# Cross-attention with expert bias: key weights loaded ahead of stores, input sums and first query weights made beside the value projections, output weights renewed within one step

## What was changed

Loads: the weights of the first two query pairs go to buffers of their own (`early_pair`), pair 1 first, then pair 0; the key weights 2 to 5 are loaded between the stores of values 9 to 12, 6 and 7 ahead of the key stores. The batches of x are taken in the order 0, 4, 1, 5, 2, 6, 3, 7, so that sums, high and low parts of x can be made in two column halves `q`, the first of them beside the value projections; the low parts of the first four key weights move from POOL to DVE. Steps: ACT makes `wo_hi` 0 and 1 before `oT_hi` of step 0 and 2 and 3 after it, POOL makes all four `wo_lo` in step 0 (for group 0, DVE makes them before the steps); in a step the row maximum comes before the low part of the probabilities, the rope of a query after it, and the rounding of the coming query weights behind the exponentials. Tail: the last two batches of the router get PSUM banks of their own, and the order of their work is another.

```diff
+X_ORDER = 0, 4, 1, 5, 2, 6, 3, 7
+        early_pair = [at("early_pair0", [RA, W], F32, 198), at("early_pair1", [RA, W], F32, 102)]
-        mixes = [bank_b] * (B - 2) + [score[1], score[0]]
+        mixes = [bank_b] * (B - 2) + [score[1], attnT]
+        logit_bank = [bank_a] * (B - 2) + [score[0], probT]
+        dma_early = [sem(f"dma_early{p}") for p in range(PAIR)]
+        def nth(p):
+            return {0: 1, 1: 0}.get(p, p)
+        def pair_of(p):
+            return early_pair[p] if p < PAIR else ring_a
+        def wait_pair(eng, i, p, g):
+            if p < PAIR:
+                eng.wait_ge(dma_early[p], 16 * RA)
+            else:
+                eng.wait_ge(dma_a[i], 16 * (KV // RA + p - 1) + g * (16 * PAIR))
...
 # SP (loads and stores)
+            load_pair(1, 0)
             for i in range(KB * B):
                 store_v(i)
-                if i in (B + 2, B + 4):
-                    load_wk(RA + (i - B) // 2 - 1)
+                if i == 6:
+                    sp.wait_ge(b_lo, KB * C)
+                    load_pair(0, 0)
+                if i in (9, 10, 11, 12):
+                    load_wk(RA + i - 9)
...
-            for r in range(WK, KV):
-                load_wk(r)
-                for k in (2 * (r - WK) + 2, 2 * (r - WK) + 3):
-                    store_k(k)
-            load_pair(0, 0, first=True)
-            for k in range(KV + 2, KK):
-                store_k(k)
-                if k == 3 * KV // 2:
-                    load_pair(1, 0)
+            sp.wait_ge(x_ps, B)
+            for h in range(2):
+                load_wo(0, h)
+            load_wk(6)
+            store_k(2)
+            load_wk(7)
+            for k in range(3, KK):
+                store_k(k)
+                if k == 7:
+                    load_pair(2, 0)
+                    sp.wait_ge(a_lo, PIECES * PAIR)
+                    for h in range(2, GH):
+                        load_wo(0, h)
...
 # POOL, ahead of the steps
-            for r in range(WK):
-                pool.wait_ge(k_hi, r + 1)
-                pool.tensor_tensor(wk_lo[:, r], chunks(ring_a[:, r % RA, :]), wk_hi[:, r].bitcast(F32),
-                                   ALU.subtract).then_inc(k_lo, 1)
+            sums12(1, 0)
+            lo_w(W0, 1, 0)
+            sum3(1, 0)
+            sum4(1, 0)
+            lo_w(W3, 1, 0)
+            lo_w(W1, 1, 0)
+            lo_w(W2, 1, 0)
+            def sum_x(q):
+                cols = slice(q * 2 * S, (q + 1) * 2 * S)
+                pool.wait_ge(x_copied, (q + 1) * HB)
+                pool.tensor_tensor(x_raw[:, T1, :, cols], x_raw[:, T3, :, cols], x_raw[:, B11, :, cols], ALU.subtract).then_inc(x_summed, 1)
...
+            pool.wait_ge(mask_done, 1)
+            for q in range(2):
+                sum_x(q)
             pool.wait_ge(proj_done, U_V + KB * B)
...
                 rotate((k, 0, 0), half)
-                if k < 8:
-                    sum_x(k)
-                if k == 9:
+                if k == 0:
                     sums12(0, 0)
-                if k == 10:
+                if k == 1:
                     lo_w(W0, 0, 0)
+                if k == 2:
                     sum3(0, 0)
+                    sum4(0, 0)
+                if k == 3:
+                    lo_w(W3, 0, 0)
+                if k == 4:
+                    lo_w(W1, 0, 0)
+                if k == 5:
+                    lo_w(W2, 0, 0)
...
 # POOL, step
-            def step(g, b, lead=True, last=False):
+            def step(g, b, first=False, lead=True, last=False):
                 n = b + g * B
+                if b == 0 and not last:
+                    lo_w(W2, 3, g)
...
-                if b in (0, 1):
-                    lo_wo(g, 2 * b)
-                    lo_wo(g, 2 * b + 1)
+                if b == 0 and not first:
+                    for h in range(GH):
+                        lo_wo(g, h)
...
                     if b in (4, 7):
                         lo_w(W1, p, g)
+                    if b == 4:
                         lo_w(W2, p, g)
...
 # ACT, step
                 hi_p(n, first and b == 0)
-                if lead and not last:
-                    p = 4 if b < 5 else 5
-                    if b in (2, 5):
-                        hi_w(W0, p, g)
-                    if b in (3, 6):
-                        hi_w(W3, p, g)
-                if b == 2:
-                    hi_v(g, 1)
-                if b == 6 and not last:
-                    hi_v(g + 1, 0)
...
+                if b == 2:
+                    hi_v(g, 1)
+                if lead and not last:
+                    p = 4 if b < 4 else 5
+                    if b in (1, 4):
+                        hi_w(W0, p, g)
+                    if b in (2, 5):
+                        hi_w(W3, p, g)
+                    if b in (3, 6):
+                        hi_w(W1, p, g)
+                        hi_w(W2, p, g)
+                if b == 5 and not last:
+                    hi_v(g + 1, 0)
+                if b == 0 and not first:
+                    for h in range(2):
+                        act.wait_ge(o_done, n * GH - GH + h + 1)
+                        hi_wo(g, h)
                 act.wait_ge(pv_done, n + 1)
                 if not (first and b == 0):
                     act.wait_ge(o_done, n * GH)
                 act.activation(oT_hi[:, :], attnT[:, :], ACT.Copy).then_inc(ot_hi, 1)
-                if b == 0:
-                    for h in range(GH):
-                        if not first:
-                            act.wait_ge(o_done, n * GH - GH + h + 1)
+                if b == 0 and not first:
+                    for h in range(2, GH):
                         hi_wo(g, h)
...
 # DVE, ahead of the steps
+            def lo_wk(r):
+                dve.wait_ge(k_hi, r + 1)
+                dve.tensor_tensor(wk_lo[:, r % WK], chunks(ring_a[:, r % RA, :]), wk_hi[:, r % WK].bitcast(F32),
+                                  ALU.subtract).then_inc(k_lo, 1)
+            def lo_x(i, q):
+                cols = slice(q * 2 * S, (q + 1) * 2 * S)
+                dve.wait_ge(x_summed, 4 * (q + 1))
+                dve.wait_ge(xhi_done, 7 * q + i + 1)
+                dve.tensor_tensor(x_lo[:, X_BLOCKS[i], :, cols], x_raw[:, X_BLOCKS[i], :, cols],
+                                  x_hi[:, X_BLOCKS[i], :, cols].bitcast(F32), ALU.subtract).then_inc(xlo_done, 1)
...
-                if 8 <= k < 15:
-                    lo_x((B11, B21, B22, T1, T2, T3, T4)[k - 8], k - 7)
+                if k < 7:
+                    lo_x(k, 0)
+                elif k < 14:
+                    lo_x(k - 7, 1)
...
+            for h in range(GH):
+                dve.wait_ge(b_hi, B_O + h + 1)
+                dve.tensor_tensor(wo_lo[:, h, :], ring_b[:, h, :], wo_hi[:, h, :].bitcast(F32), ALU.subtract).then_inc(b_lo, 1)
             mask_scores(0, 0, 1)
...
 # DVE, step
                 if ahead:
                     mask_scores(b % 2, (b + FIRST) % B, n + FIRST + 1)
...
+                if not last and b == 1:
+                    add_rotated(Q0, g, B, hold[:, 3, :], qT[:, 0, 2, :])
+                if not last and b == 5:
+                    add_rotated(Q0 + 4, g, B, qT[:, 0, 3, :], qT[:, 0, 3, :])
+                if ahead:
+                    row_max(b % 2, n + FIRST + 1)
...
                 lo_p(n, first and b == 0)
-                if ahead:
-                    row_max(b % 2, n + FIRST + 1)
...
                 if not last and b in ROPES:
+                    slot, head, half = ROPES[b]
+                    rope_query(hold[:, slot, :], head, Q0 + b, g, half, 0)
                     rope_query(None, head, Q0 + b, g, half, 1)
...
 # PE, tail
+            def tail(h):
+                if h == 1:
+                    ffn_xT(B - 2)
+                if h == GH - 1:
+                    ffn_logits(B - 2)
+                    ffn_kept(B - 3)
+            output(B - 1, STEPS - 1, False, False, KV - 1, True, tail)
```

More of the change, by code:

```diff
@@ L349, in load_pair @@
                     row = (group * GH + r + 2 * i) * P
-                    sp.dma_start(ring_a[:, i, :], wq[bass.ds(g * (GH * P) + row, P), :]).then_inc(dma_a[i], 16)
+                    sp.dma_start(pair_of(p)[:, i, :], wq[bass.ds(g * (GH * P) + row, P), :]).then_inc(
+                        dma_early[p] if p < PAIR else dma_a[i], 16)
             def load_wv(i):
@@ L472, in sum_w @@
                 if after:
-                    pool.wait_ge(w_summed, 4 * p + after + g * (4 * PAIR))
+                    pool.wait_ge(w_summed, 4 * nth(p) + after + g * (4 * PAIR))
                 pool.tensor_tensor(w_sum[:, dst - S2, :], a, b, op).then_inc(w_summed, 1)
             def sums12(p, g):
+                pair = pair_of(p)
                 for i in range(RA):
[L478 to L483, removed]
+                    wait_pair(pool, i, p, g)
+                if nth(p):
+                    pool.wait_ge(a_lo, PIECES * nth(p) + g * (PIECES * PAIR))
+                sum_w(S1, pair[:, 1, 0:2 * P], pair[:, 1, 2 * P:], ALU.add, p, g)
```

(111 more changed lines are left out.)

149 lines of the change are left out of this document (63 added, 86 removed).

## The computation

```python
def reference(x, ctx, pos, mask, Wq, Wk, Wv, Wo, router_weight, router_bias, expert_bias):
    x = x + xattn(layernorm(x), ctx, ctx, pos, mask, Wq, Wk, Wv, Wo)
    x = x + ffn(layernorm(x), router_weight, router_bias, expert_bias)
    return x
# x, ctx: (8, 128, 512) f32; mask: (8, 128, 128)
def xattn(query, key, value, position_ids, src_mask, Wq, Wk, Wv, Wo):   # H, KVH, D = 32, 8, 128
    q = (query @ Wq).reshape(nb, q_len, H, D).transpose(0, 2, 1, 3)
    k = (key @ Wk).reshape(nb, q_len, KVH, D).transpose(0, 2, 1, 3)
    v = (value @ Wv).reshape(nb, q_len, KVH, D).transpose(0, 2, 1, 3)
    q = q * cos + _rotate_half(q) * sin
    k = k * cos + _rotate_half(k) * sin
    k, v = repeat(k, 4), repeat(v, 4)
    scores = einsum('bhqd,bhkd->bhqk', q, k) / sqrt(D)
    attn = softmax(where(mask == 0, -1e9, scores))
    return (attn @ v).transpose(0, 2, 1, 3).reshape(nb, q_len, H * D) @ Wo
def ffn(h, router_weight, router_bias, expert_bias):                    # 64 experts, top 8
    scores = softmax(h @ router_weight.T + router_bias)
    w_dense = scores kept at the top 8 of each row, 0 elsewhere
    return h * w_dense.sum(-1) + w_dense @ expert_bias
```

## The kernel as it stood

| | |
|---|---|
| time, median of 3 runs | 711.57 us (711.41 to 711.84) |
| profiled execution: time, span | 711.99 us, 710.2 us |
| TensorE (PE) busy | 617.0 us, 87% |
| VectorE (DVE) busy | 484.4 us, 68% |
| GpSimd (POOL) busy | 433.5 us, 61% |
| ScalarE (ACT) busy | 394.2 us, 56% |
| mean granted TensorE clock | 0.93 |
| `wo_lo` subtractions (128x512) on POOL | 32 of 1376 ns in the mean |

### Its profile

One profiled execution on the slowest core, in us unless ns is written; L12 is line 12 of the kernel. 1 busy time (PEld: TensorE's weight loads), 2 busy tenths in 40 slices (PEclk: granted clock), 3 DMA queues, 4 the chain that ended last, 5 costly groups with the idle time before them and its releaser, 6 DMA issues.

```text
span 710.2 us, 10564 instructions
## 1 busy us (share of the span) xinstructions
PE 617.0 (87%) x2980; PEld 507.5 (71%) x2980; DVE 484.4 (68%) x781; ACT 394.2 (56%) x1047; POOL 433.5 (61%) x394
## 2 busy tenths in 40 slices
PE   8999775487589979997999899799979998987985
PEld 7888553365468868886887688688868877876773
DVE  5635456654577767776786777677767867784886
ACT  5325335255556756665666567566656665584553
POOL 5326348874767766766695677677676954355422
PEclk9999978698789989998999899899989998999998
DMA  9932212410111111112102111111121011000011
GB/s 304 309 114 89 84 62 86 144 49 1 60 45 59 41 52 33 57 45 74 44 27 60 47 59 44 47 39 47 44 74 44 15 44 46 30 16 1 16 44 61
DMA packets 30817, 45.40 MB, mean 64 GB/s; under 512 B 3008, under 2 KB 11328, under 8 KB 30784
## 3 DMA queue, kind: packets, MB, share of 16 engines
q1 hardware_dynamic: 30256, 43.95, 19.2%
q0 software_dynamic: 384, 1.05, 0.4%
q10 hardware_dynamic: 144, 0.00, 0.0%
HBM read 35.03 MB, written 9.96 MB: 63 GB/s over the span
## 4 chain that ended last, share of the span: by engine, by line
POOL 31%; issue 26%; PE 21%; ACT 10%; DVE 10%; DMA 2%; POOLq 0%; SPq 0%; DVEq 0%; ACTq 0%
POOL rot L463 9%; POOL probs L572 6%; POOL wo_lo L468 5%; POOL w_lo L505 5%; POOL w_sum L474 4%; ACT probs L831 4%; DVE negmax L1143 2%; ACT rot L701 1%; PE score L1498 1%; PE outp L1517 1%; PE bank_a L1370 1%; DMA ring_a<-in_wk 1%; PE outp L1519 1%; PE outp L1518 1%; ACT rot L700 1%
## 5 line engine op out<-in xcount | busy, mean ns | idle before, releaser
L463 POOL TENSOR_TENSOR rot<-rot,sinT 128x512 f32<-128x512 f32 x80 | 124.1, 1551 | 60.7 <-ACT rot L701 60.7
L831 ACT ACTIVATE probs<-score,negmax 128x128 f32<-128x128 f32 x256 | 90.7, 367 | 123.9 <-DVE negmax L1143 123.9
L1517 PE MATMUL outp<-wo_hi,oT_hi 128*128 128x512 f32 x240 | 100.4, 418 | 36.8 <-POOL wo_lo L468 35.0
L572 POOL TENSOR_TENSOR probs<-probs,rsum 128x512 f32<-128x512 f32 x64 | 67.4, 1053 | 53.7 <-DVE rsum L1149 53.7
L1519 PE MATMUL outp<-wo_hi,oT_lo 128*128 128x512 f32 x240 | 97.6, 407 | 0.0
L1518 PE MATMUL outp<-wo_lo,oT_hi 128*128 128x512 f32 x240 | 97.3, 405 | 0.0
L1517 PEld LDWEIGHTS outp<-wo_hi,oT_hi 128*128 128x128 f32 x240 | 46.8, 195 | 52.9 <-POOL wo_lo L468 39.8
L1370 PE MATMUL bank_a<-x_hi,w_hi 128*128 128x512 f32 x128 | 56.4, 441 | 21.4 <-DVE x_lo L1079 13.5
L1156 DVE TENSOR_TENSOR resid<-resid,outp 128x512 f32<-128x512 f32 x60 | 41.1, 684 | 49.5 <-PE outp L1519 49.2
L1498 PEld LDWEIGHTS score<-kT,qT 128*128 128x128 f32 x512 | 68.4, 195 | 5.2
L1168 DVE TENSOR_TENSOR oT_lo<-attnT,oT_hi 128x512 fp32r<-128x512 f32 x64 | 44.2, 691 | 37.7 <-ACT oT_hi L938 37.7
(11 more groups left out here) (248 smaller groups left out, 1549.9 us busy)
## 6 DMA issues: line engine op xcount, KB each, us to landing
ring_a<-in_wq SPq DMA_DIRECT2D x32, 256.0 KB, 2.9
ring_b<-in_wo SPq DMA_DIRECT2D x32, 256.0 KB, 2.5
v_dram<-v_stage SPq DMA_DIRECT2D x16, 256.0 KB, 3.0
v_raw<-v_dram SPq DMA_DIRECT2D x16, 256.0 KB, 2.6
k_dram<-k_stage SPq DMA_DIRECT2D x14, 256.0 KB, 2.0
kT<-k_dram SPq DMA_DIRECT2D x14, 256.0 KB, 2.7
ctx_in<-in_ctx SPq DMA_DIRECT2D x8, 256.0 KB, 2.7
ring_b<-in_wv SPq DMA_DIRECT2D x8, 256.0 KB, 7.6
```

Source lines behind the costliest of these rows:

```text
L463: pool.tensor_tensor(rot[:, k0 % 2, :], rot[:, k0 % 2, :], sinT[:, half * W:(half + 1) * W], ALU.mult).then_inc(sin_done, 1)
L572: pool.tensor_tensor(probs[:, p], probs[:, p], rsum[:, p, :].unsqueeze(2).broadcast_to([P, GH, S]), ALU.mult).then_inc(soft_done, 1)
L831: last = act.activation(probs[:, p, h, :], heads(score[p][:, :])[:, h, :], ACT.Exp, bias=negmax[:, p, h:h + 1], accum_out=sums[:, p, h:h + 1])
L1517: pe.matmul(ps[:, :], oT_hi[:, cols], w[0], start=h == 0, stop=False)
```

## Timing with the edit

The edit saved 7.7% of the run time.

| | before | after |
|---|---|---|
| time, median of 4 runs each | 711.49 us | 656.11 us (654.95 to 658.37) |
| ratio | | 0.9226, 95% interval 0.9201 to 0.9251 |
| span of the profiled execution | 710.2 us | 654.3 us |
| mean granted TensorE clock | 0.93 | 0.965 |
| TensorE busy | 617.0 us, 87% | 598.5 us, 91% |

The account below looks back on a forecast made before the run. TensorE was taken to set the end, slowed by recurring waits for the output weights' low parts. Gains of 38 + 28 + 1 = 67 us take 711.6 to 644 us, between 624 and 672 in 8 of 10 cases.

Parts of the forecast that it names:

- The step from the wait to the gain of the loop: At seven head-group changes, waiting and lowered clock cost 7 us each; 5.5 us of each returns, 38 us in all.
- The strongest way to end slower: Held-up GpSimd rotation keeps each boundary's 7 us plus one, VectorE gives nothing back before the loop: about 719 us; slower 0.03.
- The step ahead of the loop: Ahead of the loop, three stretches of idle TensorE and lowered clock cost about 50 us together; 28 us taken as gain.
- VectorE in the key stage: Ahead of the loop: the inputs' DVE work (14.74 and 22.42 us busy of 30) is moved, not removed, filling the stage.
- The tail: At the end of the kernel, behind the loop: the change gives 1 us.

## Review

### Why the prediction was right in direction and 12 us too low

**The main cause.** The kernel went from 711.5 to 656.1 us. 34.9 us of the 55.9 us of span come from the 64 steps. Before, TensorE stood 4.4 to 4.6 us at six of the seven changes of head group for the low parts of the new output weights, 4.0 us in two parts at the last one and 3.9 us in group 0 (35.0 us in all), and then ran for a few microseconds at the lower clock (granted clock 0.50 in the 4 us behind each of the six). With only the renewal of these weights undone (the order in which ScalarE rounds them and GpSimd subtracts them) the changed kernel took 685.0 us, and its inner groups were back at 64.9 us, from 59.7 to 61.3; so VectorE's new order of work, which that kernel keeps, gives the inner groups next to nothing alone. Nor is the renewal a cause by itself: put alone into the kernel before it gave 710.1 us against 710.9. With VectorE's new order (row maximum ahead of the low part of the probabilities, rope behind it) beside it, it gave 679.8 us against 709.4, and 31.3 of the 34.9 us of the loop. The two parts together are the cause of the loop's gain. Of the other 21 us, 19.9 come from ahead of the loop and 1.1 from the tail.

**The step from the wait to the gain of the loop: too high at a change, and incomplete in its reason.** The prediction took 7 us as the price of a change of group (4.5 of waiting, 2.5 of lower clock), expected 5.5 us of it back at each of seven changes, and 38 us in all. The whole loop gave 34.9 us, but these seven changes gave only 27.8: 3.5 to 5.5 at each of the first six, 2.2 at the last. The other 7.2 us came in group 0, which the seven leave out: TensorE stood 3.9 us there for its first output weights. So the total came close in part by luck. What the prediction had too small is what stays of each 7 us, for which it left 1.5: 2.1 us of waiting at each of six changes, and behind four of them some 1.5 us of lower clock.

It put the gain on the weights being ready and named the rotation and the low part of the probabilities only as what would be left over. In fact they decide whether there is a gain. GpSimd now makes four subtractions in a row, and a rotation waits behind them. VectorE waits for this rotation, and the low part of the probabilities, which TensorE needs next, stands behind it in VectorE's program. This is GpSimd (start us, us) in the changed kernel:

```profile
286.76 5.05 POOL L491 TENSOR_TENSOR wo_lo<-ring_b,wo_hi 128x512 fp32r<-128x512 f32 x4 [4.72 <-ACT wo_hi L783]
291.75 1.31 POOL L486 TENSOR_TENSOR rot<-rot,sinT 128x512 f32<-128x512 f32 x1
```

and VectorE and TensorE at the same change:

```profile
289.25 0.70 DVE L1195 SCALAR_TENSOR_TENSOR score<-score,mask_bias 128x512 f32<-128x512 f32 x1
293.18 1.42 DVE L1063 TENSOR_TENSOR qT<-hold,rot 128x512 f32<-128x512 f32 x1 [3.24 <-POOL rot L486]
294.53 0.68 DVE L1203 TENSOR_REDUCE negmax<-score 128x4 f32<-128x512 f32 x1
295.13 0.67 DVE L1222 TENSOR_TENSOR pT_lo<-probT,pT_hi 128x512 fp32r<-128x512 f32 x1
```

```profile
295.86 0.50 PE L1416 MATMUL attnT<-pT_hi,v_hi 128*128 128x512 f32 x1 [2.08 <-DVE pT_lo L1222]
```

VectorE stands 3.24 us, TensorE 2.08 us. With VectorE's old order the first half of a rope (1.75 us) lay between as well, and TensorE waited 4.1 us: nearly the whole old wait under a new name. With the rotation ahead of the four subtractions VectorE's wait for it was gone, and the kernel took 641.3 us. So the change left 15 us of the same kind behind.

**The strongest way to end slower: half of it happened.** The prediction's rival was that the held-up rotation would keep all 7 us at each change, and that VectorE would give nothing back ahead of the loop (719 us). The mechanism is real, and with VectorE's old order it took back the whole gain (710.1 us). In the change it took back 2.1 us of waiting at each of six changes and the clock behind four. It was not more because VectorE's rope moved behind the low part of the probabilities. That the row maximum also moved ahead was read as a cost only. It also lets the exponentials start sooner, 1.4 us behind the start of the query product of step 0 in the changed kernel and 2.8 us behind it with the renewal alone, and with them ScalarE's copies of the output weights and GpSimd's rotation; how much this alone gives was not measured.

**The step ahead of the loop: 28 us predicted, 19.9 measured up to the first attention output.** The prediction summed the idle time and the lower clock of three stretches of 30 us, some 50 us, and took a bit more than half. The last of these stretches, 170 to 200 us, reaches 10 us into the loop and holds the wait of 3.9 us in group 0. Counted with group 0 the step gave 27.1 us, near the 28, and then nearly all of the missing 11 us lie at the seven changes of group. Two parts of the step were of different kinds all the same:

- Up to the first query product the gain was 21.2 us. Before, ScalarE stood 23.6 us for key weights whose loads stood behind stores, up to 8.2 us at once. Loading them earlier, alone, gave 696.4 us against 710.9 and brought that product forward by 13.8 us. The other 7.4 us go with the wait for the inputs' low parts, which fell from 13.5 to 5.6 us when their sums and low parts were made earlier; that part was not run alone.
- Between the first query product and the first attention output nothing was gained (56.9 to 58.2 us), though most of the idle time of the stretch from 170 to 200 us (12.1 us) lay there. The waits there for the low part of the probabilities (7.5, now 8.6 us) and for a copy of a partial query product (3.6, now 5.4) stay and grow a little; what would shorten them was not tried. The change adds work there: VectorE makes four subtractions for group 0 in 3.86 us ahead of the first masked scores. Whether this is what lengthened the stretch by 1.3 us is open. Group 0 fell from 65.3 to 58.1 us, but these subtractions are not the main reason: with GpSimd making them in group 0 as well, and only the renewal and VectorE's order in the kernel before, it took 59.6 us.

**VectorE in the key stage: right.** The prediction warned that the inputs' subtractions would fill it. VectorE is busy for 28.96 of 30 us between 80 and 110 us in the changed kernel, and 5.6 us of waiting for them are left at the end of the stage.

**The tail: right.** 1 us predicted, 1.1 measured.

### What to carry to other kernels

A wait that ends on one input of a matmul says what came last, not what is next. Before pricing its removal, follow what each in-order engine does behind the work that is moved: here 33 us of waiting for one operand went, 29 us came on another, and the time hardly moved until a second engine's order was changed too. Idle time of a stretch may be counted as a gain only for the waits whose releasing chain the change touches.

### What the runs showed of the hardware

**A gap of about 2 us sometimes cost the clock as well.** The six gaps of 2.1 us in the loop of the changed kernel look alike, but behind four of them the clock fell (mean 0.57 to 0.66 over about 4 us, 0.66 from 296 us on), and behind two it stayed at 1.00 (from 236 us on). Full inner groups with the dip took 61.1 to 61.3 us, those without 59.7: 1.5 us each. In the kernel before with the renewal and VectorE's order six gaps of the same length all had the dip (0.57 to 0.65), while a gap of 2.57 us in group 0 had none. With gaps of 0.8 us at most (the rotation made ahead of the four subtractions) the clock stayed at 1.00 and these groups took 58.3 to 58.4 us. Where it fell, it fell to the lower of two levels (0.50 from 298 to 300 us). The Trainium skill, "TensorE: Matmul & The Clock Gate" (Part 1), gives the two as 1.2 and 2.4 GHz, and the trace agrees: behind a gap of 4.43 us in the kernel before, matmuls of 512 columns start 0.43 us apart, and 0.23 us apart once the clock is back.

**A float32 operation of VectorE with both inputs in SBUF ended some 0.55 us behind the one that GpSimd had running.** In the changed kernel's trace VectorE's 128x512 operations on two tensors, both in SBUF, took 0.67 to 0.69 us where GpSimd was idle or waiting and up to 1.78 us beside it; with one input in PSUM they stayed at 0.65 to 0.69. Two neighbours in the changed kernel's key stage, the first with a PSUM input:

```profile
66.13 0.68 DVE L1058 TENSOR_TENSOR kT<-bank_b,cosT 128x512 f32<-128x512 f32 x1
67.39 1.77 DVE L1063 TENSOR_TENSOR kT<-kT,rot 128x512 f32<-128x512 f32 x1 [0.58 <-POOL rot L486]
```

The Trainium skill, "GPSIMD Engine Reference" (section 8, Key points), says that GpSimd shares its SBUF interfaces with VectorE and contends with VectorE's instructions that have two SBUF inputs; the trace agrees, with a factor of up to 2.6 (1.77 over 0.68).

The factor is not a fixed one. In each of 106 cases in that trace where such an operation started while one of GpSimd ran, it ended 0.54 to 0.59 us behind the end of that one, whether it had started early or late in it. And it is not always VectorE that pays. Here the first operation of VectorE starts 0.06 us ahead of GpSimd's and keeps its 0.68 us, while GpSimd takes 1.78 us and not its 1.3; the second starts beside it and ends at 278.99 us, 0.55 us behind GpSimd:

```profile
276.60 0.68 DVE L1058 TENSOR_TENSOR qT<-hold,cosT 128x512 f32<-128x512 f32 x1
276.66 1.78 POOL L530 TENSOR_TENSOR w_lo<-w_sum,w_hi 128x512 fp32r<-128x512 f32 x1
277.32 1.67 DVE L1063 TENSOR_TENSOR qT<-qT,rot 128x512 f32<-128x512 f32 x1
```

So moving such subtractions from GpSimd to VectorE can cost VectorE more than the time of a free one: the four for group 0, made there in a row, took 3.86 us, where four free ones would take about 2.7 (an estimate, 4 x 0.68).
